# Inner products in four 32-column strips of TensorE, one sample each, with two chunks of products kept

### What does this kernel compute?

```python
e = jnp.stack([tbl_f[ids[:, f]] for f in range(26)], axis=1)          # 2048 x 26 x 128
combined = jnp.concatenate([dense[:, None, :], e], axis=1)            # 2048 x 27 x 128
interactions = jnp.einsum('bfd,bgd->bfg', combined, combined)
flat = interactions[:, IU0, IU1]                                      # pairs i < j: 351
h = jnp.concatenate([dense, flat, dense], axis=1)                     # 607
h = jnp.maximum(h @ W_top1 + b_top1, 0.0)                             # 512
h = jnp.maximum(h @ W_top2 + b_top2, 0.0)                             # 256
y = h @ W_top3                                                        # 1
```

### Which lines change?

Each sample gets its own matmul, 27 columns by 27, and the four samples of a group write to four strips of 32 PSUM partitions. A batch becomes 16 groups in place of 4. Two memsets of VectorE clear the two PSUM banks at the start. ScalarE takes a batch with two copies, of 27 and of the first 13 columns again, so that the wrapped columns stand behind the others. Two chunks of products are kept, in place of one. Each sample of the group is written to DRAM with one DMA in place of two (40 columns wide), and the reads of the pairs follow the new layout.

```diff
-GROUP_COLS = MEMBERS * FEATURES
-BATCH_GROUPS = 4
+STRIP = P // MEMBERS
+BATCH_GROUPS = 16
+WIDE = FEATURES + SHIFTS
+USED_ROWS = (MEMBERS - 1) * STRIP + FEATURES
+GRAM_SLOTS = 2
-SCRATCH_DMAS = 2 * MEMBERS
+SCRATCH_DMAS = MEMBERS
...
     if kind == "gram":
-        return 4 * BATCH_GROUPS * GROUP_COLS
+        return 4 * BATCH_GROUPS * 2 * FEATURES
...
             for s in members:
-                engine.dma_start(to[0:FEATURES, :, s], own[s:GROUP_COLS:MEMBERS, s]).then_inc(written, 16)
-                engine.dma_start(to[FEATURES:, WRAP_F:, s],
-                                 own[s:MEMBERS * SHIFTS:MEMBERS, s, WRAP_F:]).then_inc(written, 16)
+                engine.dma_start(to[:, :, s], own[s * STRIP:s * STRIP + FEATURES]).then_inc(written, 16)
...
+                if n == 0:
+                    pe.wait_ge(gram_cleared, 2)
                 for a in range(BATCH_GROUPS):
-                    q = b * BATCH_GROUPS + a
-                    group = emb[:, t % EMB_SLOTS, q].rearrange("d f s -> d (f s)")
-                    last = nc.tensor.matmul(gram_ps[n % 2][0:GROUP_COLS, a * GROUP_COLS:(a + 1) * GROUP_COLS],
-                                            group, group, start=True, stop=True)
+                    for s in range(MEMBERS):
+                        member = emb[:, t % EMB_SLOTS, b * BATCH_GROUPS + a, :, s]
+                        last = nc.tensor.matmul(gram_ps[n % 2][s * STRIP:s * STRIP + FEATURES,
+                                                               a * FEATURES:(a + 1) * FEATURES],
+                                                member, member, start=True, stop=True)
...
-                if b == 0 and t % CHUNK_TILES == 0 and t:
-                    act.wait_ge(scratch_out, 16 * SCRATCH_DMAS * (t // CHUNK_TILES))
+                if b == 0 and j == 0 and c >= GRAM_SLOTS:
+                    act.wait_ge(scratch_out, 16 * SCRATCH_DMAS * (c - GRAM_SLOTS + 1))
...
-                nc.scalar.copy(to[0:GROUP_COLS, :, :, q0:q0 + BATCH_GROUPS],
-                               gram_ps[n % 2][0:GROUP_COLS, 0:BATCH_GROUPS * GROUP_COLS].rearrange(
-                                   "r (q g s) -> r s g q", q=BATCH_GROUPS, s=MEMBERS)).then_inc(gram_taken, 1)
+                src = gram_ps[n % 2][0:USED_ROWS, 0:BATCH_GROUPS * FEATURES].rearrange(
+                    "r (q g) -> r g q", q=BATCH_GROUPS)
+                nc.scalar.copy(to[0:USED_ROWS, 0:FEATURES, q0:q0 + BATCH_GROUPS], src)
+                nc.scalar.copy(to[0:USED_ROWS, FEATURES:, q0:q0 + BATCH_GROUPS], src[:, 0:SHIFTS]
+                               ).then_inc(gram_taken, 1)
...
+            for bank in gram_ps:
+                nc.vector.memset(bank[:, 0:BATCH_GROUPS * FEATURES], 0.0).then_inc(gram_cleared, 1)
```

More of the change, by code:

```diff
@@ L60 @@
 PAIR_ROWS = SHIFTS * PAIR_F
-WRAP_F = FEATURES - SHIFTS
+WIDE = FEATURES + SHIFTS
+USED_ROWS = (MEMBERS - 1) * STRIP + FEATURES
+GRAM_SLOTS = 2
 H1_TILES, H2_TILES = HID1 // P, HID2 // P
@@ L163, in build @@
     events = schedule()
-    scratch = nc.dram_tensor("gram_scratch", [2, FEATURES + SHIFTS, FEATURES, MEMBERS, CHUNK_GROUPS], F32).ap()
-    last_scratch = nc.dram_tensor("last_scratch", [2, FEATURES + SHIFTS, FEATURES, MEMBERS, GROUPS], F32).ap()
+    scratch = nc.dram_tensor("gram_scratch", [2, FEATURES, WIDE, MEMBERS, CHUNK_GROUPS], F32).ap()
+    last_scratch = nc.dram_tensor("last_scratch", [2, FEATURES, WIDE, MEMBERS, GROUPS], F32).ap()
     with ExitStack() as ctx:
@@ L185, in build @@
         one_hot = sb("one_hot", [P, RING, 2 * CHUNK], F32R)
-        gram = sb("gram", [P, MEMBERS, FEATURES, CHUNK_GROUPS])
+        stage = sb("stage", [P, MEMBERS * FEATURES * CHUNK_GROUPS])
         raw_pairs = sb("raw_pairs", [PAIR_ROWS, PAIR_TILES, CHUNK])
@@ L200, in build @@
         y_row = h1[0:1, 0, :]
[L202 to L205, removed]
+        slot_cols = WIDE * CHUNK_GROUPS
+        gram = stage[:, 0:GRAM_SLOTS * slot_cols].rearrange("r (n g q) -> r n g q", n=GRAM_SLOTS, g=WIDE)
+        last_at = (CHUNKS - 1) % GRAM_SLOTS * slot_cols
+        last_gram = stage[:, last_at:last_at + slot_cols].rearrange("r (j g q) -> r j g q", j=CHUNK_TILES, g=WIDE)
         spare = emb[:, EMB_SLOTS - 1].rearrange("d q f s -> d (q f s)")
@@ L211, in build @@
         for f in PICKED:
-            home, first = (spare, TURNS[NT - 1][0][0]) if f in TURNS[NT - 1][0] else (gram_flat, PICKED[0])
+            home, first = (spare, TURNS[NT - 1][0][0]) if f in TURNS[NT - 1][0] else (stage, PICKED[0])
             at = (PART_AT[f] - PART_AT[first]) * DIM
@@ L216, in build @@
         wxb_at = PART_AT[TURNS[NT - 1][0][0]] * DIM
-        wxb_sb = gram_flat[:, wxb_at:wxb_at + HID1]
+        wxb_sb = stage[:, wxb_at:wxb_at + HID1]
         unit_ps = pb("unit_ps")
@@ L235, in build @@
         one_hot_ready, one_hot_used, turn_taken = sem("one_hot_ready"), sem("one_hot_used"), sem("turn_taken")
-        gram_ready, gram_taken = sem("gram_ready"), sem("gram_taken")
+        gram_cleared, gram_ready, gram_taken = sem("gram_cleared"), sem("gram_ready"), sem("gram_taken")
         scratch_out, last_out = sem("scratch_out"), sem("last_out")
@@ L288, in read_pairs @@
                 n = MEMBERS * groups
-                row = FEATURES * n
                 for k in range(PAIR_TILES):
-                    first = of[1 + PAIR_F * k, PAIR_F * k, 0, :]
+                    first = of[PAIR_F * k, PAIR_F * k + 1, 0, :]
                     src = bass.AP(tensor=first.tensor, offset=first.offset,
-                                  ap=[[row, SHIFTS], [row + n, PAIR_F], [1, n]])
-                    sp.dma_start(raw_pairs[:, k, col:col + n], src
-                                 ).then_inc(pairs_in[k], 16)
+                                  ap=[[n, SHIFTS], [WIDE * n + n, PAIR_F], [1, n]])
+                    sp.dma_start(raw_pairs[:, k, col:col + n], src).then_inc(pairs_in[k], 16)
             def bounce(c):
                 sp.wait_ge(gram_taken, GRAM_BATCHES * CHUNK_TILES * (c + 1))
-                write_members(sp, gram, scratch[c % 2], range(MEMBERS), scratch_out)
+                write_members(sp, gram[:, c % GRAM_SLOTS], scratch[c % 2], range(MEMBERS), scratch_out)
                 if c:
@@ L308, in bounce_tile @@
                 sp.wait_ge(gram_taken, GRAM_BATCHES * (TILES - 1 + j))
-                write_members(sp, last_gram[j], last_scratch[j], range(2) if j else range(MEMBERS),
+                write_members(sp, last_gram[:, j], last_scratch[j], range(2) if j else range(MEMBERS),
                               last_out if j else scratch_out)
@@ L494, in take_batch @@
                 act.wait_ge(gram_ready, n + 1)
-                last = t >= TILES - CHUNK_TILES
-                if b == 0 and t % CHUNK_TILES == 0 and t:
-                    act.wait_ge(scratch_out, 16 * SCRATCH_DMAS * (t // CHUNK_TILES))
+                c, j = divmod(t, CHUNK_TILES)
+                if b == 0 and j == 0 and c >= GRAM_SLOTS:
+                    act.wait_ge(scratch_out, 16 * SCRATCH_DMAS * (c - GRAM_SLOTS + 1))
                 if n == 0:
                     act.wait_ge(low_split, turn_tables(NT - 1)[0])
-                    act.wait_ge(dense_summed, 1)
-                to = last_gram[t % CHUNK_TILES] if last else gram
-                q0 = b * BATCH_GROUPS + (0 if last else t % CHUNK_TILES * GROUPS)
-                nc.scalar.copy(to[0:GROUP_COLS, :, :, q0:q0 + BATCH_GROUPS],
-                               gram_ps[n % 2][0:GROUP_COLS, 0:BATCH_GROUPS * GROUP_COLS].rearrange(
-                                   "r (q g s) -> r s g q", q=BATCH_GROUPS, s=MEMBERS)).then_inc(gram_taken, 1)
+                to = last_gram[:, j] if c == CHUNKS - 1 else gram[:, c % GRAM_SLOTS]
+                q0 = b * BATCH_GROUPS + (0 if c == CHUNKS - 1 else j * GROUPS)
+                src = gram_ps[n % 2][0:USED_ROWS, 0:BATCH_GROUPS * FEATURES].rearrange(
[3 more added lines that the diff above has]
+                               ).then_inc(gram_taken, 1)
             def take_turn(c, turn):
@@ L556, in _ @@
                     act.wait_ge(gram_taken, GRAM_BATCHES * TILES)
-                    write_members(act, last_gram[1], last_scratch[1], range(2, MEMBERS), last_out)
+                    write_members(act, last_gram[:, 1], last_scratch[1], range(2, MEMBERS), last_out)
         @block.vector
```

### What does the profiler show before the change?

One profiled execution on the slowest core, in us unless ns is written; L12 is line 12 of the kernel. 1 busy time (PEld: TensorE's weight loads), 2 busy tenths in 40 slices (PEclk: granted clock), 3 DMA queues, 4 the chain that ended last, 5 costly groups with the idle time before them and its releaser, 6 DMA issues.

```text
span 404.9 us, 7375 instructions
## 1 busy us (share of the span) xinstructions
PE 370.7 (92%) x2976; PEld 351.2 (87%) x2976; DVE 198.2 (49%) x338; ACT 167.2 (41%) x360; POOL 277.3 (68%) x292
## 2 busy tenths in 40 slices
PE   0777999799999999999999999999999999898787
PEld 0677998799999989999999989999999989896776
DVE  1899693431668063922576163913385164601010
ACT  3261626163443436253435335353535335353322
POOL 5777777777777777777777777777777777772000
PEclk9998999699999999999999999999999999999969
DMA  8688526762285225652265428632475323633210
GB/s 207 263 292 221 87 79 102 171 116 80 64 154 152 97 53 117 166 135 58 72 167 134 96 56 131 167 112 55 78 174 127 89 62 90 159 75 75 35 29 2
DMA packets 62571, 46.55 MB, mean 115 GB/s; under 512 B 41845, under 2 KB 56405, under 8 KB 62538
## 3 DMA queue, kind: packets, MB, share of 16 engines
q1 hardware_dynamic: 51194, 26.88, 29.9%
q0 software_dynamic: 9216, 18.89, 17.2%
q10 hardware_dynamic: 2128, 0.31, 0.5%
HBM read 38.69 MB, written 7.36 MB: 114 GB/s over the span
## 4 chain that ended last, share of the span: by engine, by line
PE 60%; POOL 21%; issue 8%; DMA 7%; ACT 2%; ACTq 1%
POOL rows L374 21%; PE mlp_ps L458 20%; PE turn_ps L418 19%; PE gram_ps L402 16%; DMA rows<-tbl,index 6%; PE unit_ps L387 5%; ACT emb L484 1%; ACTq L258 1%; ACTq L259 0%; ACT emb L517 0%; DMA index<-gathered_ids 0%; ACT hidden L529 0%; ACT hidden L533 0%; ACT emb L489 0%; ACT gram L503 0%
## 5 line engine op out<-in xcount | busy, mean ns | idle before, releaser
L374 POOL DMA_INDIRECT rows<-tbl,index x288 | 277.1, 962 | 89.8 <-issue 85.4
L572 DVE TENSOR_TENSOR one_hot<-ids_sb,row_ps 128x512 fp32r<-128x512 int32 x272 | 166.8, 679 | 150.0 <-PE turn_ps L418 144.4
L418 PE MATMUL turn_ps<-one_hot,halves 128*128 128x256 f32 x1088 | 157.0, 297 | 6.9 <-DVE one_hot L572 5.4
L418 PEld LDWEIGHTS turn_ps<-one_hot,halves 128*128 128x128 f32 x1088 | 142.7, 196 | 10.4 <-DVE one_hot L572 6.0
L402 PE MATMUL gram_ps<-emb 128*108 128x108 f32 x1024 | 106.6, 262 | 5.3 <-ACT emb L489 4.4
L402 PEld LDWEIGHTS gram_ps<-emb 128*108 128x108 f32 x1024 | 102.5, 174 | 7.9 <-ACT emb L484 6.9
L503 ACT COPY gram<-gram_ps 108x432 f32<-108x432 f32 x128 | 66.5, 519 | 46.2 <-PE gram_ps L402 41.2
L484 ACT COPY emb<-unit_ps 128x512 f32<-128x512 f32 (+1 forms) x80 | 43.7, 547 | 77.9 <-PE unit_ps L387 74.8
L387 PE MATMUL unit_ps<-eye_sb,rows 128*128 128x128 f32 x288 | 46.7, 281 | 14.2 <-DMA rows<-tbl,index 14.0
L387 PEld LDWEIGHTS unit_ps<-eye_sb,rows 128*128 128x128 f32 x288 | 34.1, 144 | 19.4 <-issue 13.5
L458 PE MATMUL mlp_ps<-pairs,wp 117*128 117x256 f32 (+1 forms) x324 | 50.4, 301 | 0.0
(11 more groups left out here) (14 smaller groups left out, 28.9 us busy)
## 6 DMA issues: line engine op xcount, KB each, us to landing
ids_sb<-picked_ids SPq DMA_DIRECT2D x32, 256.0 KB, 6.7
gram_scratch<-gram SPq DMA_DIRECT2D x28, 182.2 KB
rows<-tbl,index POOLq DMA_INDIRECT x288
gram<-tbl SPq DMA_DIRECT2D x6, 512.0 KB, 6.9
raw_pairs<-gram_scratch SPq DMA_DIRECT2D x21, 117.0 KB
emb<-tbl SPq DMA_DIRECT2D x2, 640.0 KB, 14.5
gram_scratch<-gram SPq DMA_DIRECT2D x28, 42.2 KB
x_tile<-x_t SPq DMA_DIRECT2D x16, 64.0 KB
```

Source lines behind the costliest of these rows:

```text
L374: nc.gpsimd.indirect_dma_start(out=rows[:, n % ROW_SLOTS, a, :], out_offset=None, in_=tables[f], in_offset=bass.IndirectOffsetOnAxis(ap=in ...
L418: last = nc.tensor.matmul(turn_ps[(NT * c + turn) % 2][:, a * CHUNK:(a + 1) * CHUNK], halves[:, half, at:at + DIM], one_hot[:, (PICKS * c ...
L572: nc.vector.tensor_tensor(one_hot[:, i % RING, 0:size], ids_sb[:, slot, 0:size], row_ps[:, at:at + 1].broadcast_to([P, size]), ALU.is_equa ...
```

### How fast was the old version?

| | before |
|---|---|
| median of 3 runs, us | 407.78 (406.82 to 408.72) |
| profiled execution, us | 406.76 |
| its span, us | 404.9 |
| granted TensorE clock, mean | 0.979 |
| PE busy, us (share of the span) | 370.7 (92%) |
| PE weight load busy, us | 351.2 (87%) |
| VectorE busy, us | 198.2 (49%) |
| ScalarE busy, us | 167.2 (41%) |
| GpSimd busy, us | 277.3 (68%) |

### Faster or slower?

The kernel now needs 6.6% more time.

The change made the kernel slower: 436.38 us (median of 4 runs, 431.75 to 438.31) against 408.25 us, a ratio of 1.0661 with a 95% interval of 1.0614 to 1.0707.

A forecast was written before the change was run, and what follows sets the result against it. GpSimd's gathers and TensorE were taken to bound the kernel almost equally. From 407.8 us, 1 us came off before the last gather's end, 1.5 and 2.3 us behind it, giving 403 us, range 396 to 420.

The forecast's parts named there:

- Two engines bound this kernel almost equally: Whole kernel: GpSimd's gathers need about 363 us, untouched by the change; TensorE is busy 92% of the span.
- the strips overlap: Inner products on TensorE: 4096 records of 27 columns run partly side by side, some 20 ns each, 82 us in all.
- about 25 us less TensorE work: Inner products over the whole kernel: TensorE's cost falls from 106.6 us to 82 us.
- the gathers then set the pace: Before the last gather ends: less TensorE work buys almost nothing, perhaps 1 us from an earlier last transpose.
- the sum: Whole kernel: savings of about 5 us, 407.8 - 1 - 1.5 - 2.3, giving 403 us.
- The tail: About 33 us behind the last gather: TensorE sets the time, so savings of 1.5 and 2.3 us count there.
- the last inner products: Behind the last gather: this TensorE work shrinks from 6.6 us to about 5.1 us.
- ScalarE's stop behind its DMA issues: Behind the last gather: two DMA issues on ScalarE's queue in place of four roughly halve its 4.58 us stop.
- TensorE's wait behind it: Behind the last gather: TensorE's wait for ScalarE is roughly halved too, saving some 2.3 us.
- The way named to the other side: Inner products: strips don't overlap, TensorE needs some 65 us more, about 465 us total; slower at all had chance 0.30.

### Why was the prediction wrong?

The main cause: TensorE ran out of instructions. The change makes four times as many records of the inner products, 4096 in place of 1024, each with its weight load, and issues them in one burst for each tile of samples. In a burst a record takes about 15 ns (128 in 1.97 us), so 256 instructions are gone in 2 us. Behind the last gather, where little else moved, blocks of 256 came 3.46 us apart, and while loads of ids were in flight one stall lasted 7.70 us. In the trace after, TensorE stood 56.1 us without any wait that the profile names, and not at all before. Two runs show that this made the kernel slower. With 15/16 of the later id loads' bytes left out, and all matmuls kept, the stalls fell to 18.3 us and the time from 436.4 to 405.8 us, while the same cut took only 2 us off the kernel before. With only two of each four samples' inner products computed, the stalls were gone and the time was 400.6 us.

The Trainium skill's page "Runtime: NRT & Kernel Launch", section "Instruction fetch mechanics", says that an engine's instructions come in blocks of 16 KiB, 256 of them, which the sequencer fetches over its own DMA queue while it runs the block before. The trace agrees: 48 transfers of 16.5 KB (12096 matmul records and weight loads are 47.25 times 256), and exactly 256 of them between the last two stalls. It also calls the cost "mostly hidden"; here it wasn't, with 56.1 us in sight, and the measurement decides.

Point by point:

- "Two engines bound this kernel almost equally": right. With half the inner products, or with fewer bytes of ids, TensorE waited for the gathers (43.4 and 22.4 us), and GpSimd waited for TensorE about 2 us.
- That the strips overlap, with some 20 ns a record and 82 us in all: right in kind and too cautious. The records took 69.4 us, 17 ns each. With only two strips in use a record cost 28 ns: the strips work side by side. The Trainium skill says so on the page "TensorEngine Tiling (Array Packing)", section "Key Properties"; the trace agrees.
- The step that failed: "about 25 us less TensorE work", with nothing put against it. I priced what the array does with a matmul, and put at nothing, without a reason, what it takes to bring its instructions in. The inner products saved 37.2 us of busy time, more than forecast; TensorE's time without work grew by 50.9 us.
- "the gathers then set the pace" before the tail (the stretch behind the last gather): wrong for the same reason. GpSimd waited 28.1 us for TensorE, against 2.1 us before, and the last transposes came 27 us later.
- The clock, which the sum left out: the granted clock fell from 1.00 to 0.50 (2.4 to 1.2 GHz) for longer, and TensorE's busy time other than the inner products was 282.0 us in place of 264.1. Ahead of the tail it stood at 0.50 for 41 us in place of 10; but for 3.4 us at the start, as before, each such stretch begins in a stall or within 2 us behind one, so this is part of their price. In the tail it is not shown to be (next point).
- The tail: the last inner products were to shrink from 6.6 to 5.1 us. They took 7.1 us to the next work of TensorE, 2.95 us of it two stalls. ScalarE's stop behind its DMA issues was to be halved: it went from 4.58 to 2.79 us, and TensorE's wait behind it from 3.13 to 1.41 us, 1.7 us saved of a forecast 2.3. In the execution profiled, half clock in the last dense layers, for 20.5 us in place of 6.8, took more than that back, and the tail grew from 33.1 to 37.7 us. It need not: with fewer bytes of ids, whose loads all lie ahead of the tail, half clock stood there for 6.8 us, and the tail took 30.1 us, 3.0 us less than before, of a forecast 3.8. Why the clock stayed low longer isn't shown.
- The way named to the other side, strips that run one after another at 42 ns, was the wrong one: they overlapped, and the kernel was slower all the same. Its time of 465 us doesn't follow from its terms either: 407.8 and 65 make 473 us.

What stays open: by sharing what the other transfers hold up the instructions. The id loads are shown to matter, and in the long stalls the transfer of instructions took no longer than elsewhere (1 us) but started late, in the longest as an id load landed. The writes of the products, whose share of the stalls wasn't isolated, may matter too.

### What carries over to other kernels?

Before splitting a matmul into smaller ones, count instructions as well as columns: divide 256 by two for the weight loads, multiply by the time of a record, and compare with what a block of instructions takes to arrive: 3.5 us here when little else moved, and beside broadcast loads a stall alone lasted up to 7.70 us. A short burst can live from what is already there (251 records ran here ahead of the longest stall), a longer one stalls, and an idle engine that waits for "issue" in the middle of a batch, at a fixed count of instructions, is the sign of it. Spreading the burst helps only if the spreading doesn't delay what depends on it, or cost as much in changes between kinds of matmul.

### What did the hardware show that was not expected?

- Four strips of 32 columns gave a pace of 15 ns a record, for 27 columns of fp32, against 103 ns a record for 108 columns by wide matmuls: the same four samples took 62 ns in place of 103.
- Instructions compete with data: cutting 128 partitions to 8 in the broadcast loads of ids took the longest stall from 7.70 to 1.8 us.
- Going from 32-column work to 128-column work and back costs: four look-ups between batches took 0.67 us in place of 0.48 us. The Trainium skill's page "TensorEngine Tiling (Array Packing)", section "Key Properties", says that a change of tiling mode drains TensorE. That would fit: with batches as small but not alternated, the look-ups of the whole run took 160.6 us, and alternated 172.2 us. No run isolates the drain itself.
- After 7.70 us without work the clock was 0.50 over the next 4.8 us, and the same look-ups took 0.23 us each in place of 0.12.
